# The feature product of a transformer layer's FFN as a weighted running sum on VectorE instead of a chain of matmuls

**Trace summary.** The page is one execution under the profiler, slowest core; times in us unless marked ns, Lnnn a source line. Parts: engine busy times, 40 slices in busy tenths (PEclk is TensorE's granted clock), DMA queues, the critical chain, the costliest instruction groups (busy, mean ns, idle before and its releaser), DMA issues.

```text
span 1835.9 us, 40861 instructions; the slowest of 8 cores (1823.9 to 1835.9 us)
## 1 busy us (share of the span) xinstructions
PE 1677.4 (91%) x16002; PEld 835.1 (45%) x16002; DVE 803.2 (44%) x1673; ACT 1291.7 (70%) x1738; POOL 495.5 (27%) x665
## 2 busy tenths in 40 slices
PE   3779999999899999999999999999999999999885
PEld 1334445445444445445444445545544444545542
DVE  2423535444374534354255534544346454433433
ACT  0235687888836688878945688778873768888883
POOL 0222324122142423113133422313114241313211
PEclk8889999999999999999999999999999999999987
DMA  7674545253263636244245734434226454323113
GB/s 148 116 140 117 122 124 111 58 134 82 56 167 94 169 84 151 56 122 102 45 124 117 176 78 131 117 90 116 50 82 163 139 121 124 83 53 110 45 33 128
DMA packets 332558, 196.22 MB, mean 107 GB/s; under 512 B 289295, under 2 KB 305679, under 8 KB 332368
## 3 DMA queue, kind: packets, MB, share of 16 engines
q1 hardware_dynamic: 326912, 184.64, 39.7%
q0 software_dynamic: 4656, 8.92, 3.3%
q10 hardware_dynamic: 800, 0.05, 0.0%
HBM read 85.00 MB, written 33.55 MB: 65 GB/s over the span
## 4 chain that ended last, share of the span: by engine, by line
PE 65%; ACT 10%; DVE 7%; SPq 6%; DMA 6%; issue 5%; POOL 1%; DVEq 0%; ACTq 0%; POOLq 0%
PE psS L671 21%; PE psF L671 20%; PE psS L702 12%; PE psO L725 11%; ACT s_probs L902 7%; SPq L651 3%; ACT s_ct L916 3%; DVE s_xln L853 2%; DVE s_st L839 2%; DMA s_xl<-x 1%; DMA s_xr<-x 1%; DMA s_xlnT<-s_xln 1%; DMA s_wv<-wv_r 1%; SPq L625 1%; PE psS L765 1%
## 5 line engine op out<-in xcount | busy, mean ns | idle before, releaser
L902 ACT ACTIVATE s_probs<-psS 128x1024 bf16<-128x1024 f32 (+2 forms) x1280 | 1065.6, 899 | 402.2 <-PE psS L702 398.3
L976 POOL TENSOR_TENSOR s_probs<-s_probs,s_tril 128x256 bf16<-128x256 bf16 x512 | 338.4, 680 | 1252.3 <-ACT s_probs L902 1251.9
L725 PEld LDWEIGHTS psO<-s_v,s_probs 128*128 128x128 bf16 x8704 | 351.4, 98 | 183.9 <-issue 40.1
L725 PE MATMUL psO<-s_v,s_probs 128*128 128x65 bf16 x8704 | 374.7, 194 | 26.2 <-DVE s_combn L828 20.2
L702 PE MATMUL psS<-s_qx,s_k 64*128 64x512 bf16 (+2 forms) x1392 | 357.1, 337 | 19.1 <-ACT s_probs L902 18.7
L702 PE MATMUL psS<-s_q,s_k 64*128 64x512 bf16 (+2 forms) x1392 | 357.1, 337 | 18.1 <-ACT s_probs L902 10.3
L671 PE MATMUL psF<-s_xlnT,s_wqk 128*128 128x512 bf16 x984 | 255.2, 388 | 27.9 <-DMA s_xlnT<-s_xln 25.4
L671 PE MATMUL psS<-s_xlnT,s_wqk 128*128 128x512 bf16 x1064 | 268.1, 384 | 4.0 <-DMA s_wqk<-wqk_p 4.0
L824 DVE RECIPROCAL s_rc<-psO 128x4 f32<-128x4 f32 (+1 forms) x272 | 47.1, 173 | 333.7 <-PE psO L725 332.4
L671 PEld LDWEIGHTS psS<-s_xlnT,s_wqk 128*128 128x128 bf16 x1064 | 95.2, 98 | 144.4 <-issue 48.3
L671 PEld LDWEIGHTS psF<-s_xlnT,s_wqk 128*128 128x128 bf16 x984 | 85.9, 99 | 163.0 <-issue 69.7
(11 more groups left out here) (71 smaller groups left out, 1024.4 us busy)
## 6 DMA issues: line engine op xcount, KB each, us to landing
s_xl<-x SPq DMA_DIRECT2D x64, 512.0 KB, 4.7
s_xr<-x SPq DMA_DIRECT2D x64, 512.0 KB, 5.3
out<-s_xr SPq DMA_DIRECT2D x62, 512.0 KB, 3.1
s_qx<-s_q SPq DMA_DIRECT2D x256, 64.0 KB, 2.0
s_k<-s_kst SPq DMA_DIRECT2D x512, 32.0 KB, 1.9
s_wqk<-wqk_p POOLq DMA_DIRECT2D x8, 512.0 KB, 7.8
s_ct<-s_combn SPq DMA_TRANSPOSE x136, 2.4
s_wv<-wv_r POOLq DMA_DIRECT2D x4, 512.0 KB, 7.1
```

What stands on the lines that cost most here:

```text
L725: mm = e.matmul(psO[:, k * 65:(k + 1) * 65], P[:, o:o + 128], s_v[:, (kt * NH + r.h) * 65:(kt * NH + r.h + 1) * 65], start=opening, stop=r ...
L902: w.on(e.activation(s_probs[(a % 2) * 2 + j][:, c0:c1], psS[:, o + c0:o + c1], AF.Exp, bias=0.0, scale=0.125), scored, 2 * a + j + 1).then ...
L976: w.on(e.tensor_tensor(dg, dg, tri, ALU.mult), expd, 2 * a + j + 1).then_inc(masked, 1)
```

**Timings so far.**

| | before |
|---|---|
| median of 3 runs | 1837.25 us |
| lowest, highest | 1835.16, 1960.96 us |
| profiled execution, span of its slowest core | 1835.9 us |
| spans of its 8 cores | 1823.9 to 1835.9 us |
| mean granted TensorE clock | 0.977 to 0.980 |
| TensorE (PE) busy | 1677.4 us, 91% |
| ScalarE (ACT) busy | 1291.7 us, 70% |
| VectorE (DVE) busy | 803.2 us, 44% |
| GpSimd (POOL) busy | 495.5 us, 27% |
| chain that ended last, by engine | PE 65%, ACT 10%, DVE 7%, SPq 6%, DMA 6%, issue 5% |

**Computes.**

```python
# x: [32, 2048, 1024] f32; 16 heads of 64
x = x + attention(layernorm(x))         # causal mask, q/k/v and output projections with biases
# FFN, on y = layernorm(x); M = 64, INNER = 16
s = einsum('btd,dm->btm', y, Win) + bin_
h = relu(s[..., None] * W1 + b1)        # [b, t, 64, 16]
g = einsum('btmh,mh->btm', h, W2) + b2  # the feature product
out = einsum('btm,md->btd', g, Wout) + bout
x = x + out
```

**Change tried.** In stages 0 to 13 (all but the last two) the chain FC is gone. VectorE forms the sum: FA 0 multiplies the first relu tile by its column of W2 into `s_acc` (f32, 128 x 512, in the memory of `s_xln[1][0]`), FA 1 to 7 each add the next tile times its column. A DMA on SyncE's queue (FD) copies the odd half, partitions 64 to 127 of `s_acc`, over partitions 0 to 63 of `s_s`, and FG on VectorE adds the two halves and b2 into `s_g`. In the list, the relus move from behind SC at once (or spread over four chains) to one pair behind each chain from SC on, each pair of FA one chain later, FD behind the fourth chain after SC and FG behind the sixth; the V chains 0 and 1 of the next stage move from ahead of SC to behind it; WO becomes eligible from the seventh chain on. The later layer norms and SC, which write `s_xln[1]`, wait for FG.

```diff
--- before.py
+++ after.py
@@ -73,6 +73,7 @@
 
 
 LATE = 7
+G_AT = 6
 LAGS = (("SC", "OP", 7.5), ("FC", "SC", 12.0), ("WO", "FC", 1.0))
 
 
@@ -182,9 +183,6 @@
         for u in range(3):
             for k in range(2):
                 chain("QK", nx, u, k)
-    if has_n and has_e:
-        for t in range(2):
-            chain("V", nx, t, 0)
     sc = len(C)
     if tail >= 0:
         for g in (tail,):
@@ -195,16 +193,16 @@
                     H.append(("WO", epi, t, r, len(C), []))
     elif has_e:
         chain("SC", epi)
+    if has_n and has_e:
+        for t in range(4):
+            chain("V", nx, t, 0)
     if has_n:
-        for t in range(2 if has_e else 4, 4):
-            chain("V", nx, t, 0)
         for k in range(2):
             chain("QK", nx, 3, k)
     if has_e and i < nst:
-        chain("FC", epi)
         for t in range(4):
             for r in range(2):
-                H.append(("WO", epi, t, r, len(C) + (t if has_n else 0), []))
+                H.append(("WO", epi, t, r, sc + G_AT + 1 + (t + 1) // 2, []))
     if has_n:
         for u in range(4, LATE if nx == nst - 1 else 7):
             for k in range(2):
@@ -259,7 +257,10 @@
         after(op0 + 9, ("LR", epi, 1, 1))
         after(op0 + 10 + late, ("LN", epi, 1, 2), ("T2", epi, 2, 0), ("LN", epi, 1, 3), ("T2", epi, 3, 0))
         for j in range(8):
-            after(sc + (j // 2 if has_n else 0), ("RE", epi, j, 0))
+            after(sc + j // 2, ("RE", epi, j, 0))
+            after(sc + 1 + j // 2, ("FA", epi, j, 0))
+        after(sc + G_AT - 2, ("FD", epi, 0, 0))
+        after(sc + G_AT, ("FG", epi, 0, 0))
     return C, H
 
 
@@ -424,6 +425,7 @@
     b1_h = din("b1s", [128, 8])
     bin_h = din("bin2", [128, 1])
     b2_h = din("b2", [64, 1])
+    w2_h = din("w2s", [128, 8])
     fmat_h = din("fmat", [D, 64])
     wout_h = din("wout_aug", [65, D])
     tril_h = din("tril", [128, 128], BF16)
@@ -456,6 +458,7 @@
         s_combn = [sb(f"s_combn{k}", [128, 512], BF16) for k in range(2)]
         s_g = sb("s_g", [65, 512], BF16)
         s_s = [s_xln[1][1][:, :].bitcast(F32) for _ in range(nst - 1)] + [s_xln[0][1][:, :].bitcast(F32)]
+        s_acc = s_xln[1][0][:, :].bitcast(F32)
         s_ob = sb("s_ob", [128, 1024], BF16)
         s_tril = sb("s_tril", [128, 128], BF16)
         s_bqk = sb("s_bqk", [128, 16], F32)
@@ -463,6 +466,7 @@
         s_b1 = sb("s_b1", [128, 8], F32)
         s_bin = sb("s_bin", [128, 1], F32)
         s_b2 = sb("s_b2", [64, 1], F32)
+        s_w2 = sb("s_w2", [128, 8], F32)
         s_eps = sb("s_eps", [128, 1], F32)
         s_warm = sb("s_warm", [128, 1], F32)
         s_st = [sb(f"s_st{i}", [128, 48], F32) for i in range(2)]
@@ -535,6 +539,7 @@
         rstd = [sem(f"rstd{k}") for k in range(2)]
         xlnd = [sem(f"xln{k}") for k in range(2)]
         relud, biased = sem("relud"), sem("biased")
+        summed, odd_in, g_done = sem("summed"), sem("odd_half_in"), sem("g_done")
         xt_in = [sem(f"xlnT_from{k}") for k in range(2)]
         x2t_in = [sem(f"x2lnT_from{k}") for k in range(2)]
         ct_in = [sem(f"ct_from{k}") for k in range(2)]
@@ -553,6 +558,16 @@
         def passes(i):
 
             return 2 if i == nst - 1 else 1
+
+        def summed_on_vector(i):
+
+            return i < nst - 2
+
+        def second_buffers_free(w, i):
+
+            if i:
+                w.wait_ge(relud, 8 * i)
+                w.wait_ge(g_done, min(i, nst - 2))
 
         def pass_tokens(i, g):
             n = QB // passes(i)
@@ -633,7 +648,9 @@
                     unit = i * NP + t
                     i, t0, nt = blocks(nst)[i]
                     w.wait_ge(normed, 2 * (unit + 1))
-                    if i >= 2:
+                    if i >= 2 and summed_on_vector(i - 2):
+                        w.wait_ge(summed, 8 * (i - 1))
+                    elif i >= 2:
                         psum_ready(w, ("FC", i - 2, 0, 0))
                     e.dma_start_transpose(
                         s_ct[i % 2][:, t * QB + t0 * 128:t * QB + (t0 + nt) * 128].rearrange(
@@ -654,6 +671,10 @@
                         c = slice(u * QB, (u + 1) * QB)
                         e.dma_start(s_qx[0:64, c], s_q[64:128, c]).then_inc(q_in[u], 16)
                         e.dma_start(s_qx[64:128, c], s_q[0:64, c]).then_inc(q_in[u], 16)
+                elif s.kind == "FD":
+                    w.wait_ge(summed, 8 * (i + 1))
+                    w.wait_ge(relud, 8 * (i + 1))
+                    e.dma_start(s_s[i][0:64, :], s_acc[64:128, :]).then_inc(odd_in, 16)
                 elif s.kind == "WO" and s.b == 1:
                     out_of_psum(w, ("WO", i, t, 0))
                     out_of_psum(w, ("WO", i, t, 1))
@@ -761,7 +782,10 @@
                         return s_fmat[:, c * 64:c * 64 + 128]
                     chain(s, f, features, lambda c: ct[:, c, :])
                 elif s.kind == "WO":
-                    out_of_psum(w, ("FC", i, a * passes(i) // 4, 0))
+                    if summed_on_vector(i):
+                        w.wait_ge(g_done, i + 1)
+                    else:
+                        out_of_psum(w, ("FC", i, a * passes(i) // 4, 0))
                     e.matmul(psF[f], s_g[0:65, a * 128:(a + 1) * 128], s_wout[0:65, b * 512:(b + 1) * 512],
                              start=True, stop=True, skip_group_check=True).then_inc(full[f], 1)
                 elif s.kind == "BR":
@@ -787,7 +811,7 @@
                 if b and (i or a >= 2):
                     w.wait_ge(k_in[(a - 2) % NP], 64 * (i if a < 2 else i + 1))
                 bias = s_bqk[:, a + 8 * b:a + 8 * b + 1]
-                w.wait_ge(consts, 16 * 6)
+                w.wait_ge(consts, 16 * 7)
                 if act:
                     w.on(e.activation(dst, psF[f], AF.Identity, bias=bias), *filled(key)).then_inc(free[f], 1)
                 else:
@@ -845,8 +869,8 @@
                     src = row(i, b) if a else x_source(i, b)[0]
                     w.wait_ge(rstd[a], 2 * i + b // 2 + 1)
                     done = x2t_in[b % 2] if a else xt_in[b % 2]
-                    if a and i:
-                        w.wait_ge(relud, 8 * i)
+                    if a:
+                        second_buffers_free(w, i)
                     if i or b >= 2:
                         w.wait_ge(done, 32 * i + 16 * (b // 2))
                     for h in range(2):
@@ -855,7 +879,7 @@
                                                s_mv[a][:, b * 2:b * 2 + 1], s_rs[a][:, b:b + 1],
                                                ALU.subtract, ALU.mult)
                     norm.then_inc(xlnd[a], 1)
-                elif s.c1 < 8:
+                elif s.kind in PSF_KINDS and s.c1 < 8:
                     continue
                 elif s.kind in ("QK", "V"):
                     if not on_act(s):
@@ -866,12 +890,29 @@
                     w.on(e.tensor_tensor(xr, psF[bank[key]], xr, ALU.add),
                          *filled(key)).then_inc(free[bank[key]], 1)
                 elif s.kind == "SC":
-                    if i:
-                        w.wait_ge(relud, 8 * i)
-                    w.wait_ge(consts, 16 * 6)
+                    second_buffers_free(w, i)
+                    w.wait_ge(consts, 16 * 7)
                     tk = pass_tokens(i, a)
                     w.on(e.tensor_scalar(s_s[i][:, tk], psF[bank[key]][:, 0:tk.stop - tk.start], s_bin[:, 0:1],
                                          None, ALU.add), *filled(key)).then_inc(free[bank[key]], 1)
+                elif s.kind == "FA":
+                    relu = s_ct[i % 2][:, a * QB:(a + 1) * QB]
+                    w2 = s_w2[:, a:a + 1]
+                    w.wait_ge(relud, 8 * i + a + 1)
+                    if a == 0:
+                        for k in range(2):
+                            w.wait_ge(x2t_in[k], 32 * (i + 1))
+                        e.tensor_scalar(s_acc, relu, w2, None, ALU.mult).then_inc(summed, 1)
+                    else:
+                        w.on(e.scalar_tensor_tensor(s_acc, relu, w2, s_acc, ALU.mult, ALU.add),
+                             summed, 8 * i + a).then_inc(summed, 1)
+                elif s.kind == "FG":
+                    if i:
+                        for r in range(2):
+                            psum_ready(w, ("WO", i - 1, 3, r))
+                    w.wait_ge(summed, 8 * (i + 1))
+                    w.on(e.scalar_tensor_tensor(s_g[0:64, :], s_acc[0:64, :], s_b2[:, 0:1], s_s[i][0:64, :],
+                                                ALU.add, ALU.add), odd_in, 16 * (i + 1)).then_inc(g_done, 1)
                 elif s.kind == "FC":
                     if i and a == 0:
                         psum_ready(w, ("WO", i - 1, 3, 1))
@@ -887,7 +928,7 @@
         def scalar(e):
             w = Waiter(e)
             for dst, src in ((s_tril, tril_h), (s_bqk, bqk_h), (s_w1, w1_h), (s_b1, b1_h), (s_bin, bin_h),
-                             (s_b2, b2_h)):
+                             (s_b2, b2_h), (s_w2, w2_h)):
```

(2 more changed lines are left out.)

**Outcome.** Change in run time: +1.3%.

The changed kernel takes 1859.2 us (median of 4 runs, 1858.39 to 1862.48). Against the kernel before, run beside it, the ratio is 1.0131, 95% interval 1.0115 to 1.0147: it is slower by 24 us, where 1820 us were forecast.

A forecast was written before the change was run, and what follows sets the result against it. TensorE was taken to bound the kernel: 1837 us, less 25.6 us of removed matmuls, plus 8 us of VectorE latency, gave 1819.6, say 1820 us. The range was 1808 to 1840 us, 8 times in 10.

The forecast's parts named there:

- matmul time taken out should come off the end, as long as nothing new makes TensorE wait: Mid-run and late stretches: no engine but TensorE is near its limit, so removed matmul time, 25.6 us, shortens the run.
- about 1 us in some stages: Possible cost of relus spread over chains that VectorE overtakes, and of FG waiting for the DMA.
- VectorE's latency: Passes stand ahead of evictions and psO's emptying; 112 passes, each holding TensorE up perhaps 0.07 us, cost 8 us.
- 14 chains of eight matmuls are worth 25.6 us: The removed FC chains, each 1.83 us in the chain of waits when nothing cuts in, save 25.6 us on TensorE.
- The wait for psO: TensorE waits for VectorE to empty psO's single bank (425 ns); passes ahead of it add delay, within the 8 us.
- VectorE's own time: Passes and additions at 0.63 us add 79 us, less 10 us of evictions: 803 to about 872 us, not the limit.
- The copy has mostly landed when the addition needs it: FD sits two chains ahead of FG, so mostly the odd half has landed before the joining addition.
- The strongest way to the other side: VectorE waits for relus or the odd half while banks and psO wait: 3 us a stage, 42 us, about 1854 us.

**Why the prediction was wrong.**

**The main cause of the slowdown: TensorE now comes to two places in a stage's FFN before their inputs are there, above all to SC.** SC, the chain that reads the transposed second layer norm, was moved ahead of two V chains, so TensorE arrives before the transposes have landed: it waits 39.7 us at SC against 10.2. In the kernel before, this move alone cost 40 us (ratio 1.022, 1.020 to 1.024); in the changed order with no feature product at all it cost 39 us (1847 against 1808 us). The second place is the first WO, which waits for the sum that VectorE, a copy and an addition hand over. With SC behind its two V chains, this sum costs 39 us (1847 against 1808 us without it). The two do not add up: together they cost 51 us (1859 against 1808), so taking back either of them alone leaves 1847 us, 12 us better than the changed kernel.

**The step that failed** is "matmul time taken out should come off the end, as long as nothing new makes TensorE wait". The forecast left the move of SC out of its sum, that is, at nothing, without a reason; and it put the waits for relus and for the copy at "about 1 us in some stages", outside the sum too. Its only cost was VectorE's latency at 8 us, which the runs do not show.

**TensorE bounds the kernel, and 14 chains of eight matmuls are worth 25.6 us**: right in kind, a little low. With these chains left out and nothing in their place the kernel took 1803.7 us, 31 us less. That gain was there, and was given back with 24 us more, 55 us in all.

**Where the 55 us went.** The profiled executions of the kernel without the product and of the changed one span 1800.7 and 1860.9 us, 60 us apart. TensorE stands at SC for 39.7 us against 8.5, 31 us more; it waits 13.8 us for the joined sum, where there was no such wait; its other waits together are level. And it is busy 15 us longer (1674.6 against 1659.3) with the same 15890 matmuls, as the mean granted clock is 0.970 and no longer 0.979.

**The clock turns a wait into more than itself.** TensorE's granted clock falls from 2.4 to 1.2 GHz behind some of these stalls: after one of 3.90 us, six matmuls took 2.37 us, 0.40 us each, where a chain of eight took 1.83 us, 0.23 each. The Trainium skill, TensorE: Matmul & The Clock Gate, Part 1, describes a gate that halves the array's clock by how busy it has been lately. It gives start-to-start times of 426.7 ns at the lower clock and 215.7 ns at the higher for 512 columns; weight loads 0.43 us apart behind the stall agree with the first, and 0.23 us per matmul in an undisturbed chain, with the end of the last one counted, lies a little above the second.

**VectorE's latency, 112 passes at 0.07 us, 8 us**: wrong in kind. With each pass on 1 column instead of 512 the ratio to the kernel before is 1.0129 against 1.0131, and with the V chains put back 1.0065 against 1.0077: nothing beyond the intervals. That took 54 us of work off VectorE; what the fixed 0.21 us of a pass costs was not tried by itself. The wait for psO, which was to grow, went from 20.2 to 21.2 us (on average over the eight cores from 17.0 to 21.5 us, but it is 20.7 us in the kernel without the product too, so the passes did not bring it).

**VectorE's own time** was forecast at 872 us and measured at 874.6, by luck. An accumulating pass takes 749 ns, not 631, and the new instructions take 92 us together, not 79; but the busy time counts only once the stretches in which two instructions overlap in the profile, and these grew by 8 us. The Trainium skill, VectorE: DVE Perf Modes, Mode 2×_2P, says that an operation on one tensor in SBUF can use both read ports and one on two tensors cannot. The order of the times agrees, 481 ns for the first pass (one tensor) and 749 for the accumulating ones; these also add, and no run separates the two. The layer norm's pass, on one tensor too, takes 619 ns.

**The copy has mostly landed when the addition needs it, as two chains lie between**: half right. VectorE waits for the copy 7 times in 14, 13.3 us in all. What counts is who waits behind it: WO is eligible right after the addition. With the V chains put back ahead of SC, the copy stood behind stores of k in SyncE's queue in all 14 stages, issued 0.8 to 4.9 us after the last pass and not 0.14 us as in the changed kernel, and TensorE waited 30.9 us for the joined sum. This and the clock (0.973 against 0.979, about 11 us) are of the size of the 39 us that the sum costs in that order. The two V chains cover the one wait or shorten the other: ahead of SC they leave 8.5 us there and 30.9 us at WO, behind it 39.7 and 13.8 us.

**The strongest way to the other side** named VectorE standing before relus or the odd half while banks and psO wait behind it, at 1854 us. The time was near the measured one; the path was another. VectorE does wait 28 us for relus, but TensorE's waits for psO and for banks that VectorE empties (the evictions of g and the joined sum apart) were 35 us before and 32 us after. What reached TensorE from VectorE's new steps came through WO, 13.8 us.

**What stays open.** With SC behind the V chains and WO one chain later (except in the fourth stages) the kernel is level with the one before, 1834.9 us, and 27 us above the run without the sum. Its clock is 0.971 against 0.979 (about 14 us), WO waits 10 us for the joined sum and 7 us more for evictions of other WO. That these are all, and that the later WO crowd at the end of a stage, is read from the waits and was not tried by itself.

**What to carry to other kernels.**

When a diff takes work off the bounding engine and also reorders the list, price the reordering first: for each chain that moves, look in the trace of before at when its inputs land and how long that engine would stand there. The work that seemed to be mere filler ahead of a consumer may be what hides a transfer. And a new hand-over (here sum, copy, addition, matmul) needs its consumer placed by the queue that carries the copy, not by the number of steps between them: at the same distance in steps TensorE waited 14 or 31 us, as nothing or stores of k stood ahead of the copy in SyncE's queue. Two such losses need not add up, so undo each of them alone and both together before naming a cause.

**What the runs showed of the hardware.**

Two stalls of about 4 us were each followed by a stretch at the half clock (granted 0.63 and 0.50 in the microseconds behind them). Between the kernel without the product and the changed one, 45 us more of waiting came with 15 us more busy time for the same 15890 matmuls, a third on top. The busy time hides this: it fell by only 2.8 us though 112 matmuls of some 0.23 us were gone, as the others took longer. And VectorE could be relieved of 54 us of work, in order ahead of the evictions that the bounding engine waits for, with no gain that could be measured: it was busy for 47% of the span.
